# Summing the edge attributes in the message pass instead of the attributes' pass of a four-layer graph kernel

### Which function is being tuned?

```python
h = jnp.maximum(_layernorm(x, axis=-1), 0.0)
# layer 0: messages, summed by destination
messages = relu(concatenate([h[src], h[dst]], -1) @ W_msg + b_msg)
aggregated = segment_sum(messages, dst, n)
...
# layer 1: the edge attributes (53125 x 96), summed, maximised, averaged by destination
out1 = segment_sum(edge_attr, dst, n)
cnt  = segment_sum(ones, dst, n)
out2 = where(cnt > 0, segment_max(edge_attr, dst, n), 0)
out3 = out1 / maximum(cnt, 1.0)
h = concatenate([x, out1, out2, out3, u[batch]], 1)
h = relu(h @ W1 + b1) @ W2 + b2
```

### What does the change do?

The message pass also loads each group's attributes (96 columns, a column of ones, and zeros up to 128), sums them by destination with a third product on the same one-hot, and adds all three blocks in one VectorE operation a tile. Its sums have one PSUM buffer for each tile of a group instead of two for whole groups, and are signalled tile by tile. The attributes' pass keeps only the maximum: one scan on 96 partitions, one block to turn back and place, two buffers for the turned-back blocks, and no line of carries. Preparation no longer makes that line, and two scratch areas move to another third of `aggT`.

```diff
-    def sum_pass(self, name, table, width, window_table, window_width, attention, ahead=None):
+    def message_pass(self, ahead):
...
+            edges = self.sb("msg_edges", [P, BUFS, TG, P], ctx=ctx)
+            ps_window = [self.ps(f"msg_ps_window{b}", [P, TG, D], ctx) for b in range(2)]
+            ps_sum = [self.ps(f"msg_ps_sum{t}", [P, 3, P], ctx) for t in range(TG)]
+
+            def tiles_upto(g, t=TG - 1):
+
+                return g * TG + t + 1
...
+                    def fetch_edges(i, s):
+                        g = i * SLOTS + s
+                        if g >= BUFS:
+                            sp.wait_ge(summed, tiles_upto(g - BUFS))
+                        self.fetch_attributes(sp, edges[:, s % BUFS, :, :], attributes_in[s % BUFS], g)
...
-                    pipelined(sp, [(fetch_index, 3), (fetch_window, 0)])
+                    pipelined(sp, [(fetch_index, 3), (fetch_window, 0), (fetch_edges, 0)])
...
+                        if g >= SLOTS:
+                            pool.wait_ge(summed, tiles_upto(g - SLOTS))
...
-                        at = self.aggT[:, 0:blocks, bass.ds(bases[t], P)]
-                        nc.vector.tensor_tensor(at, at, ps_sum[s % 2][:, t, :, :], ALU.add
-                                                ).then_inc(tile_added[t], 1)
+                        n = tiles_upto(i * SLOTS + s, t)
+                        dve.wait_ge(summed, n)
+                        if n > 1:
+                            dve.wait_ge(tile_added, n - 1)
+                        at = self.aggT[:, :, bass.ds(bases[t], P)]
+                        nc.vector.tensor_tensor(at, at, ps_sum[t][:], ALU.add).then_inc(tile_added, 1)
...
-                        pipelined(dve, [(acc[0], 0), (by_nodes, 5), (acc[1], 0), (hot[0], 4), (hot[1], 4), (acc[2], 0),
-                                        (add, 3), (acc[3], 0)])
+                    pipelined(dve, [(acc[0], 0), (by_nodes, 5), (acc[1], 0), (hot[0], 4), (acc[2], 0), (add, 3),
+                                    (acc[3], 0), (hot[1], 4)])
...
                     def gather_sums(i, s):
+                        g = i * SLOTS + s
                         pe.wait_ge(ev["edges_hot"], self.ready(i, s))
+                        pe.wait_ge(*self.attributes_landed(attributes_in[s % BUFS], g))
                         pe.wait_ge(ev["weighed"], self.ready(i, s))
-
-                        pe.wait_ge(tile_added[TG - 1], self.freed(i, s, 2))
                         for t in range(TG):
...
+                            if g > 0:
+                                pe.wait_ge(tile_added, tiles_upto(g - 1, t))
+                            for k in range(2):
+                                nc.tensor.matmul(ps_sum[t][:, k, :], rows[:, s, t, k * P:(k + 1) * P],
                                                  by_edge[:, s % BUFS, t, :], start=True, stop=True)
...
+                            nc.tensor.matmul(ps_sum[t][:, 2, :], edges[:, s % BUFS, t, :], by_edge[:, s % BUFS, t, :],
+                                             start=True, stop=True).then_inc(summed, 1)
...
+    def fetch_attributes(self, sp, rows, landed, g):
...
+            sp.dma_start(rows[:, :, 0:AF], src[g * GE:(g + 1) * GE, :].rearrange("(t p) f -> p t f", p=P)
+                         ).then_inc(landed, 16)
...
-    def max_pass(self, name, outT, table=None, ahead=None, first=None):
+    def attribute_max_pass(self, outT, ahead):
...
+            scan = self.sb("attr_scan", [AF, 2, GE], ctx=ctx)
+            by_edge = self.sb("attr_by_edge", [P, BUFS, TG, AF], ctx=ctx)
...
+            ps_back = [self.ps(f"attr_ps_back{b}", [P, TG, AF], ctx) for b in range(2)]
+            ps_placed = [self.ps(f"attr_ps_placed{b}", [AF, TG, P], ctx) for b in range(2)]
...
-                        for k in range(nk):
-                            sums = attributes and k == 1
-                            last = nc.vector.tensor_tensor_scan(
-                                scan[:, s % 2, k, :], (carry if sums else line)[0:bw, s % BUFS, :],
-                                ps_turned[s % turned_bufs][k % source_blocks][:],
-                                scan[:, 1 - s % 2, k, GE - 1:GE], *((ALU.mult, ALU.add) if sums else (ALU.min, ALU.max)))
-                        last.then_inc(ev["scanned"], 1)
+                        nc.vector.tensor_tensor_scan(scan[:, s % 2, :], line[0:AF, s % BUFS, :], ps_turned[s % 2][:],
+                                                     scan[:, 1 - s % 2, GE - 1:GE], ALU.min, ALU.max
+                                                     ).then_inc(ev["scanned"], 1)
...
-            edgesT = k.aggT[0:AF + 1, 0:2, :]
+            maxT, sums = k.aggT[0:AF, 0, :], k.aggT[0:AF + 1, 2, :]
             weights, ahead = k.mlp_weights(layer)
-            k.max_pass("attr", edgesT, ahead=ahead)
-            k.mlp(edgesT, weights, *ahead)
+            k.attribute_max_pass(maxT, ahead)
+            k.mlp(maxT, sums, weights, *ahead)
```

More of the change, by code:

```diff
@@ L57 @@
 HID = 1024
-SPLIT = 3
 H_BITS = 2
@@ L121, in __init__ @@
         self.window_in = [sem(f"window_in{s}") for s in range(BUFS)]
+        self.attributes_in = [sem(f"attributes_in{s}") for s in range(SLOTS)]
         self.norm_events = [sem(f"norm_{k}") for k in ("stats", "root", "rstd", "h", "turned", "kept")]
@@ L266, in prepare @@
         whole = (RQ - 1) * RT
-        lines_made = 17
+        lines_made = 16
         transfers = []
@@ L555, in load @@
             engine.dma_start(tile, source, allow_slow_non_contiguous=True).then_inc(sem, 16)
-    def sum_pass(self, name, table, width, window_table, window_width, attention, ahead=None):
+    def message_pass(self, ahead):
         nc = self.nc
-        names = ["nodes_hot", "edges_hot", "expanded", "added", "weighed", "summed"] + (["exps"] if attention else [])
+        names = ["nodes_hot", "edges_hot", "expanded", "added", "weighed"]
         ev = dict(zip(names, self.events(*names)))
-        logit_steps = self.sem("logit_steps") if attention else None
-        zeroed = self.sem("exps_zeroed") if attention else None
-        tile_added = self.events(*(f"tile_added{t}" for t in range(TG)))
+        summed, tile_added, ones_made = (self.sem(f"msg_{k}") for k in ("summed", "tile_added", "ones_made"))
+        attributes_in = self.attributes_in[0:BUFS]
@@ L572, in sum_pass @@
         with ExitStack() as ctx:
[L573 to L586, removed]
+            index = self.sb("msg_index", [P, SLOTS, TG], I32, ctx)
+            rows = self.sb("msg_rows", [P, SLOTS, TG, D], ctx=ctx)
@@ new lines, in message_pass @@
+            line = self.sb("msg_line", [P, BUFS, GE], BF16, ctx)
+            window = self.sb("msg_window", [P, BUFS, TG, D], ctx=ctx)
+            by_node = self.sb("msg_by_node", [P, BUFS, GE], ctx=ctx)
+            by_edge = self.sb("msg_by_edge", [P, BUFS, TG, P], ctx=ctx)
+            edges = self.sb("msg_edges", [P, BUFS, TG, P], ctx=ctx)
+            ps_window = [self.ps(f"msg_ps_window{b}", [P, TG, D], ctx) for b in range(2)]
+            ps_sum = [self.ps(f"msg_ps_sum{t}", [P, 3, P], ctx) for t in range(TG)]
@@ L625, in _ @@
                 def _(dve):
-                    self.start_events(dve, [ev[k] for k in ("nodes_hot", "edges_hot", "added")] + tile_added)
+                    self.start_events(dve, [ev[k] for k in ("nodes_hot", "edges_hot", "added")])
                     def by_nodes(i, s):
@@ L644, in add @@
                                                 ALU.add).then_inc(ev["added"], 1)
[L646 to L667, removed]
                     held, bases = [], []
@@ L701, in relu @@
                         nc.scalar.activation(rows[:, s, :, :], rows[:, s, :, :], ACT.Relu).then_inc(ev["weighed"], 1)
[L703 to L716, removed]
-                    pipelined(act, [(exp, 3), (weigh, 2)] if attention else [(relu, 2)])
+                    self.start_events(act, [ev["weighed"]])
+                    pipelined(act, [(relu, 2)])
                 @block.tensor
                 def _(pe):
-                    self.start_events(pe, [ev["expanded"], ev["summed"]])
+                    self.start_events(pe, [ev["expanded"]])
+                    pe.wait_ge(ones_made, 2)
                     def expand(i, s):
@@ L728, in expand @@
                         for t in range(TG):
-                            for k in range(parts):
-                                last = nc.tensor.matmul(
-                                    ps_window[s % 2][:, t, :], by_node[:, s % BUFS, t * P:(t + 1) * P],
-                                    window[:, s % BUFS, t, k * window_width:(k + 1) * window_width],
-                                    start=k == 0, stop=k == parts - 1)
+                            last = nc.tensor.matmul(ps_window[s % 2][:, t, :], by_node[:, s % BUFS, t * P:(t + 1) * P],
+                                                    window[:, s % BUFS, t, :], start=True, stop=True)
@@ L744, in gather_sums @@
```

(166 more changed lines are left out.)

81 lines of the change are left out of this document (16 added, 65 removed).

### What did one profiled run look like?

One profiled execution on the slowest core, in us unless ns is written; L12 is line 12 of the kernel. 1 busy time (PEld: TensorE's weight loads), 2 busy tenths in 40 slices (PEclk: granted clock), 3 DMA queues, 4 the chain that ended last, 5 costly groups with the idle time before them and its releaser, 6 DMA issues. The chain is left out here.

```text
span 3009.4 us, 26943 instructions
## 1 busy us (share of the span) xinstructions
PE 1401.5 (47%) x7570; PEld 1101.9 (37%) x7570; DVE 1592.1 (53%) x3250; ACT 677.6 (23%) x1524; POOL 1460.5 (49%) x1415
## 2 busy tenths in 40 slices
PE   1657776776859999987993000000004111111104
PEld 0546665666738999554553000000003000000003
DVE  3336565655669999723313666666665333333331
ACT  1111111111146777311111000000003233222231
POOL 0166666666430000111014777777752677777743
PEclk9878888888979999998997555555556555555556
DMA  2366666666326665101002665665642565555543
GB/s 60 124 179 192 195 189 194 197 191 190 95 58 159 152 154 153 42 12 15 9 14 63 196 199 185 195 198 185 195 141 68 181 202 192 177 183 182 180 153 106
DMA packets 274623, 433.07 MB, mean 144 GB/s; under 512 B 108443, under 2 KB 184589, under 8 KB 274475
## 3 DMA queue, kind: packets, MB, share of 16 engines
q1 hardware_dynamic: 208889, 252.03, 25.7%
q0 software_dynamic: 65328, 179.11, 22.2%
q10 hardware_dynamic: 258, 0.21, 0.0%
HBM read 302.15 MB, written 128.80 MB: 143 GB/s over the span
## 5 line engine op out<-in xcount | busy, mean ns | idle before, releaser
L618 POOL DMA_INDIRECT msg_rows<-message_source_table,msg_index x416 | 399.8, 961 | 300.8 <-issue 118.8
L1711 POOL DMA_INDIRECT att_rows<-att_table,lane_source x416 | 462.6, 1112 | 126.7 <-issue 126.7
L2037 POOL DMA_INDIRECT best_rows<-message_source_table,lane_source x416 | 435.0, 1046 | 167.1 <-issue 125.6
L2148 DVE SCALAR_TENSOR_TENSOR best_state<-best_state,lane_line,best_ps_rows 128x256 f32<-128x256 f32 x416 | 199.9, 480 | 385.7 <-DVE best_state L2148 194.6
L746 PE MATMUL msg_ps_sum<-msg_by_edge,msg_rows 128*128 128x128 f32 x1664 | 255.7, 316 | 171.8 <-DVE aggT L678 130.9
L746 PEld LDWEIGHTS msg_ps_sum<-msg_by_edge,msg_rows 128*128 128x128 f32 x1664 | 240.3, 227 | 202.1 <-issue 199.8
L1743 PE MATMUL att_ps_upto<-ident,att_largest 128*4 128x128 f32 x1 | 0.4, 373 | 607.4 <-DVE att_largest L1808 607.4
L678 DVE TENSOR_TENSOR aggT<-aggT,msg_ps_sum 128x256 f32 x416 | 173.7, 417 | 199.8 <-remote 157.1
L2062 ACT ACTIVATE best_ps_rows<-best_rows,lane_weight 128x256 f32<-128x256 f32 x416 | 179.2, 466 | 421.5 <-DVE best_state L2148 264.3
L2096 PE MATMUL best_ps_self<-w_selfT,hT 128*125 128x256 f32 x100 | 51.7, 671 | 469.9 <-remote 372.9
L730 PE MATMUL msg_ps_window<-msg_window,msg_by_node 128*128 128x256 f32 x832 | 228.8, 415 | 47.7 <-issue 24.3
(11 more groups left out here) (276 smaller groups left out, 2704.8 us busy)
## 6 DMA issues: line engine op xcount, KB each, us to landing
att_states<-aggT SPq DMA_DIRECT2D x104, 528.0 KB
msg_window<-message_window_table SPq DMA_DIRECT2D x416, 128.0 KB
best_states<-best_state SPq DMA_DIRECT2D x104, 512.0 KB
attr_rows<-in_edge_attr SPq DMA_DIRECT2D x103, 192.0 KB, 3.3
msg_line<-place_line SPq DMA_DIRECT2D x52, 256.0 KB
attr_line<-mask_line SPq DMA_DIRECT2D x52, 256.0 KB
attr_carry<-carry_line SPq DMA_DIRECT2D x52, 256.0 KB
msg_rows<-message_source_table,msg_index POOLq DMA_INDIRECT x416
```

The source lines that it names most:

```text
L618: nc.gpsimd.indirect_dma_start(rows[:, s, t, :], None, table, bass.IndirectOffsetOnAxis(ap=index[:, s, t:t + 1], axis=0)).then_inc(self.ro ...
L1711: nc.gpsimd.indirect_dma_start(rows[:, t % ring, :], None, self.attention_table, bass.IndirectOffsetOnAxis(ap=self.lane_source[:, t:t + 1] ...
L2037: nc.gpsimd.indirect_dma_start(rows[:, g % SLOTS, t, :], None, table, bass.IndirectOffsetOnAxis(ap=self.lane_source[:, g * TG + t:g * TG + ...
L2148: nc.vector.scalar_tensor_tensor(out=state[:, g % STATE_BUFS, t, :], in0=before, scalar=self.lane_line[:, n:n + 1], in1=weighed_row(n), op ...
```

### How fast was the old version?

| | |
|---|---|
| median of 3 runs | 3012.01 us (3011.13 to 3015.64) |
| the profiled execution's own time | 3011.25 us |
| its span in the trace | 3009.4 us |
| busy, share of the span | TensorE 47%, VectorE 53%, ScalarE 23%, GpSimd 49% |
| message pass, first to last product of the sums | 160.2 to 805.3 us |
| attributes' pass, first to last scan | 906.7 to 1219.4 us |

### What did the forecast say?

The prediction took VectorE to bound the attributes' pass and transfers to hold up the message pass. A saving of 94 us against a cost of 83 us gave 3012 - 94 + 83 = 3001 us, range 2940 to 3055.

### Faster or slower?

Run time went up by 0.82%.

The kernel takes 3037.82 us (median of 9 runs, 3031.74 to 3047.78) where the kernel before took 3014.08 us beside it: 1.0082 times as long, interval 1.0070 to 1.0094, or about 24 us more. The profiled execution has a span of 3028.7 us against 3009.4 us.

The account below looks back on a forecast made before the run.

Parts of the forecast that it names:

- The attributes' pass: Second pass, set by VectorE: dropping one of two scans saves 0.9 us a group over 104 groups, 94 us.
- The forecast of 2.1 us: Attributes' pass: VectorE's new period a group, 1.29 + 0.85 us for one scan and the one-hots, down from 3.0 us.
- The message pass: First pass, held up by transfers: 17% more bytes and wider work cost 0.8 us a group, 83 us.
- The order of the queue: Message pass: sync queue waits for sums before issuing next window, delaying windows 0.2 us a group; only in the slower case.
- case against: Message pass follows its bytes fully (109 us) and the queue delays windows 0.2 us a group: 3048 us; slower, chance 0.38.
- The sum: Whole kernel: 3012 us, less 94 in the attributes' pass, plus 83 in the message pass, gives 3001 us.
- The slow case: The case against: message pass costs 130 us for bytes and queue delay, 3048 us; chance of slower 0.38.
- low case: Message pass: existing waits absorb the added work, which then costs 0.3 us a group; kernel at 2949 us.

### Why was the prediction right and wrong?

**The main cause.** The kernel became 0.8% slower because the new load of attributes waits, in the sync engine's queue, for the sums of four groups before, and that wait stands ahead of the next group's line, windows and gather index. They are issued late. VectorE stands still for the line (121.5 us of 400 in the middle of the pass), GpSimd for the sums that then come late (133.6 us), and the message pass grew by 140 us, more than the 118 us that the attributes' pass gave back. With the attributes issued from ScalarE's queue, and bytes, products, buffers and VectorE's order unchanged, the message pass grew by only 10 us and the kernel took 2901.67 us, 0.9674 of before. So about 130 of the 140 us go with the place of that load and its wait.

The Trainium skill, in "DMA: Bandwidth & Descriptors", section "Anatomy of one DMA — SWDGE (gpsimd) path", which describes transfers that GpSimd issues, says that the DMA engines do not wait on semaphores: a wait happens on the issuing sequencer before dispatch. The trace agrees for the sync queue too: it stood 197 us of 400 at the attributes' load (122.7 + 74.2), and VectorE waited 23 times for the line behind it.

**The attributes' pass: right mechanism, mis-sized.** The prediction said that VectorE sets this pass, that one of two scans goes, and that 0.9 us a group, 94 us, would be saved. VectorE's period fell from 3.0 to 1.89 us (a scan of 1271 ns and two one-hots of 405 ns, overlapping a little), and the pass is 118 us shorter. The forecast of 2.1 us summed durations without the overlap that 3.0 us for 3.4 us of instructions had already shown.

**The message pass: the step that failed.** The prediction read the pass of before as held up by transfers at 196 GB/s and priced the added bytes (17%) and the wider work at 0.8 us a group, 83 us, or 109 us if the pass followed its bytes. It took 1.35 us a group, and nearly all of that is a wait for which the sum had nothing. (Of the 46 us for which VectorE's adding of rows waited, its row puts 41.4 to something remote, not all of it.) The bytes were not the main part: with one row of attributes a group instead of 512 but the queue as changed, the kernel still took as long as before (3007.94 us, 0.9998), without any gain from the shorter second pass; and with the windows and the line issued ahead of the attributes it took 2956.4 us with the bytes and 2960.0 us without. They cost 25 us only where the line was late. Nor was 196 GB/s a limit: with the attributes on ScalarE's queue the same stretch moved 224 GB/s.

**The order of the queue: named, and priced far too low.** The prediction had the queue's new wait only in its case against, at 0.2 us a group. It should have followed one group through the queue: a line that had been issued a median of 9.6 us ahead of the one-hot that needs it comes behind a wait that ends when VectorE starts the additions just ahead of that one-hot. Then the issue and the landing, a median of 4.45 us, are idle time of VectorE at every second group. The 130 us that go with this wait make 1.25 us a group.

**The sum.** Forecast 3012 - 94 + 83 = 3001 us; measured 3014 - 118 + 140 = 3036 us, and 3037.82 us by the runs. Two errors of 24 and 57 us partly cancelled, and the sign was wrong; that the time lies in the range of 2940 to 3055 us owes something to this luck. The slow case, 3048 us, came near the time with the wrong parts: 109 us for the bytes and 21 us for the queue.

**What the engines' work costs.** Little beside the queue: with the attributes on ScalarE's queue the message pass grew by 10 us, 0.1 us a group. The prediction's low case, that waits absorb the added work, named this mechanism: VectorE's work a group in the middle of the pass rose from 3.6 to 4.2 us and its idle time fell from 2.5 to 2.0 us, while with the change as it was the idle time rose to 3.5 us. With the windows issued first, leaving the third block out of the additions gave 0.27% (8 us), leaving the third product out 0.28% more, and two group buffers instead of one a tile nothing. The first two are about as large as the intervals (0.2% to either side). Without the third product the granted TensorE clock also fell, from a mean of 0.89 to 0.83 in the stretch, and the window products went from 422 to 466 ns, so what the product itself costs is not separated from that.

**What stays open.** By the ratios, moving the windows ahead of the attributes gave back 2.6% (1.0082 to 0.9824, 78 us) and the move to ScalarE's queue 4.1% (1.0082 to 0.9674, 123 us). That the other 45 us are the gather index, issued late in the sync queue, is suggested by GpSimd's waits for it (31.4 us in 400, none listed with the attributes on the other queue). It was not tried alone. Nor is the attributes' wait the only one ahead of the index there: the new order also puts the windows' waits for free buffers ahead of it, and with the engines' added work taken out the queue stood 67 us in 400 at the waits for free buffers (of lines, windows and indices) and 32 us at the attributes.

### What carries over to other kernels?

A load added to an issuing engine's list brings its wait with it, and everything behind it in that list inherits the wait. Before pricing the bytes, compare, for each later transfer in the list, how many groups ahead it was issued and how many it will be when the new wait has ended. A wait on a late stage of the pipeline belongs behind the loads for early stages, or on another engine's queue. That engine's list then inherits the wait, so it must have time to spare, as ScalarE had here (137 us of waiting ahead of its ReLU, 68 us of work in 400).

### What did the runs show of the hardware?

The message pass moved 193 GB/s before (300 to 700 us), with a DMA share of 0.67, and looked like a pass at its limit; with the attributes on ScalarE's queue it moved 224 GB/s at a share of 0.78, and 17% more bytes a group in nearly the same time. The granted TensorE clock was a mean of 0.84 of 2.4 GHz in 300 to 700 us after the change, with TensorE busy 294 us of 400, and 0.97 with the attributes on ScalarE's queue, busy 325 us; the products of the messages took 329 and 293 ns. It did not follow the busy time alone: with the windows first it was 0.89 at 321 us busy when only two blocks were added, and 0.91 at 303 us with one row of attributes a group. The level is one or the other of 1.2 and 2.4 GHz, and these are means. What of the gain is the clock's was not tried by itself.

The Trainium skill, in "DMA: Bandwidth & Descriptors", section "Issuing engines are not separate DMA queues", says that issuing from several engines saves only the issuing time on the sequencer, usually small beside the transfer. Here the second issuing engine was worth 4.1% of the kernel's time (123 us), because it took a wait, not an issue, out of the way. Moving that wait behind other transfers within the one queue was already worth 2.6%.
